# Twelve-stage network kernel: the expert gate moves from the slots to the combine, and GpSimd's and TensorE's order in the head-mix stage is changed

## The chip, the cores and the metric

The kernel runs on one core of a Trainium2 chip. A core has TensorE (PE, the matrix array), VectorE (DVE), ScalarE (ACT), GpSimd (POOL) and SyncE (SP, which here issues DMAs), each with its own queue of instructions that it works through in order. Engines wait for each other by semaphores only. The metric is the device time of one execution in microseconds; lower is better.

## The reference

A residual stream of 4096 tokens (4 x 1024) of width 128, in float32, goes through four layers. Each has the form of a "macaron": half a feed-forward block, an attention-like block, half a feed-forward block, each on the layer norm of the stream:

```
x = x + 0.5 * ffn(layernorm(x))
x = x + attn(layernorm(x))
x = x + 0.5 * ffn(layernorm(x))
```

The feed-forward blocks of layers 0 and 2 are mixtures of eight experts, of which each token uses the best two. That of layer 2 (layer 0 has GELU in place of ReLU):

```
top_vals, top_idx = top_k(logits, 2)
gating = softmax(logits where kept, else -1e30)
h = relu(einsum('td,edh->eth', xf, w1) + b1[:, None, :])
y = einsum('eth,ehd->etd', h, w2) + b2[:, None, :]
out = einsum('etd,te->td', y, gf)
```

The attention-like block of layer 0 mixes the 16 heads of each token among themselves: scores and values are taken token by token. Layers 1 and 3 have no experts.

## The kernel before, in words

The stream `x` stays in SBUF, tokens over the 128 partitions, 32 tiles of 128 tokens. A chunk is four tiles (512 tokens), so there are eight chunks. Twelve stages run one after the other. Four of them, `ffn0a`, `ffn0b`, `ffn2a` and `ffn2b`, are expert stages (`moe_stage`, line 651). What stands before an expert stage (the loading, `mix0`, `ffn1b`, `decay2`) also does the norm and the routing for it (class `Norm`, line 143): chunk by chunk it normalises the tokens (`stats`, `rstd_pow` on POOL, `apply`, `spread` on ACT), turns them (`turn`), takes the router's logits on PE (`logits`), picks the two experts on DVE (`pick`), counts on PE how many tokens went there before (`rank`), computes the gates (`grow` on POOL, `weigh` on DVE) and the row of each token and expert in a table in HBM (`place` on DVE, which writes `pos` and raises the semaphore `placed`), and POOL scatters the rows there by eight indirect DMAs a chunk (`scatter`, line 382). A row of the table `xs_rows` holds the 128 normalised values, the number of the row where the result goes, and the gate times 0.5: `XCOLS` = 130 columns.

An expert stage has two parts. First the slot loop: 72 slots of 128 rows, each with one expert. SP loads a slot into a ring of six, PE turns it (`turn`), multiplies by the first weights (`hidden`), DVE adds the bias (`bias`), ACT applies the function, PE multiplies by the second weights (`down`). DVE then makes the target rows and the gated bias (`prepare_y`), then `ys` = product times gate plus gated bias (`keep_y`), and POOL scatters `ys` to `y_rows` by an indirect DMA. Two slots lie between `hidden` and `down` of a slot. Second the combine: for each chunk the two results of each token come back by one DMA (`y_back`), DVE adds both to `x` (`combine`, line 813), and the next norm follows chunk by chunk (POOL's `rstd_pow`, DVE's `apply`, ACT's `spread`, PE's `turn`).

The head-mix stage `mix0` (`head_mix_stage`, line 851) goes tile by tile, n = 0 to 31. DVE forms the products of queries and keys (`times_keys`), PE sums them (`sum_scores`, line 893), ACT takes the exponential, and the products with the values are made by POOL for the first and third tile of a chunk (`times_values`, line 999, tile `prod_pv`), whose sums PE takes (`sum_values`, line 901), and by DVE for the other two. The order of each engine is written out by hand in these loops, and lags behind: at tile n of chunk c, what belongs to the norm of chunk c-1 is done at fixed places (`after`), and DVE's `place` and POOL's `grow` and `scatter` are for chunk c-2. The queues around the change are POOL's (lines 1009 to 1017), PE's (lines 925 to 943) and DVE's (lines 1076 to 1101), where DVE picks the experts of chunk c-1 at the head of the fourth tile, after waiting for the logits:

```
if after == 3:
    norm.pick(dve, c - 1, router.rb)
    norm.mark(dve, c - 1)
...
if after == 1:
    if c > 1:
        norm.weigh(dve, c - 2, marked=True)
        norm.place(dve, c - 2)
    norm.apply(dve, c - 1)
```

Of the kernel before, what the change touches and what calls it, by code (L numbers as in the profile page):

```python
# [21 lines left out]
P = 128  # L22
# [11 lines left out]
TOPK = 2  # L34
# [3 lines left out]
XCOLS = D + 2  # L38
# [57 lines left out]
def open_net(nc, st, ins):  # L96
# [7 lines left out]
    n.xnT = [sb("xnT0", [P, T]), sb("xnT1", [P, T])]  # L104
    n.pos = sb("pos", [P, NTT * TOPK], U32)
# [37 lines left out]
class Norm:  # L143
# [141 lines left out]
    def weigh(self, dve, c, marked=False):  # L285
# [4 lines left out]
        rows = self.xn[:, c % XRING]  # L290
# [6 lines left out]
        own.then(nc.vector.tensor_scalar(rows[:, 0, :, D + 1], self.p1[:], 0.5, None, ALU.mult))  # L297
        own.wait()
        own.then(nc.vector.tensor_scalar(rows[:, 1, :, D + 1], self.p2[:], 0.5, None, ALU.mult))
# [351 lines left out]
def moe_stage(nc, net, tag, layer, func, dest):  # L651

    with Scope(nc) as st:
        norm = Norm(nc, st, net, tag, dest, False)
        part = Part(nc, st, tag)
        RING, WRING, YRING = 6, 3, 6
# [4 lines left out]
        gb = part.sb("gated_bias", [P, 2, D])  # L661
# [5 lines left out]
        (w_kept, turned, xT_kept, hid_ready, hb_ready, hs_ready, y_ready, y_kept, row_step, bias_gated, first_added,  # L667
         combined) = (part.sem(k) for k in (
             "w1_kept", "slot_turned", "xT_kept", "hid_ready", "hb_ready", "hs_ready", "y_ready", "y_kept", "row_step",
             "bias_gated", "first_added", "combined"))  # L670
# [98 lines left out]
        def _(dve):  # L769
# [8 lines left out]
            def gate_of(i):  # L778
                return xr[:, i % RING, D + 1:D + 2]

            def prepare_y(i, at):
# [4 lines left out]
                need(dve, y_kept, i - 1)  # L786
                nc.vector.tensor_scalar(gb[:, i % 2, :], biases[:, bass.ds(at + FC, D)], gate_of(i), None,
                                        ALU.mult).then_inc(bias_gated, 1)

            def keep_y(i):  # L790
                dve.wait_ge(bias_gated, i + 1)
                dve.wait_ge(y_ready, i + 1)
                nc.vector.scalar_tensor_tensor(ys[:, i % YRING, :], ybank[i % 2][:, 0:D], gate_of(i), gb[:, i % 2, :],  # L793
                                               ALU.mult, ALU.add).then_inc(y_kept, 1)
# [8 lines left out]
            for s in range(NT + 2):  # L803
# [4 lines left out]
                if 1 <= s <= NT:  # L808
                    prepare_y(s - 1, at[(s - 1) // GROUP][(s - 1) % GROUP])
                if s >= 2:  # L810
                    keep_y(s - 2)

            def combine(c):
                x = norm.view(net.x, c)
# [36 lines left out]
def head_mix_stage(nc, net, tag, src, dest, router):  # L851


    with Scope(nc) as st:
# [31 lines left out]
        def _(pe):  # L886
# [38 lines left out]
            for n in range(-3, NTT):  # L925
# [14 lines left out]
                if n >= 0 and is_summed(n):  # L940
                    sum_values(n)
                if after == 3:
                    norm.rank(pe, c - 1)
# [1615 lines left out]
```

## Time and profile before

| | |
|---|---|
| time, median of 3 runs | 3232.03 us (3228.4 to 3240.31) |
| the profiled execution's own time | 3240.31 us |
| its span | 3238.5 us |
| PE busy | 2368.6 us (73%) |
| DVE busy | 2141.9 us (66%) |
| ACT busy | 1457.7 us (45%) |
| POOL busy | 890.0 us (27%) |
| DMA | 121.83 MB, mean 38 GB/s |

The span is that of the profiler, from the first to the last instruction; the time of the execution has a little around it. Busy shares are averages over twelve stages with different limits. A matmul's end is modelled, and PE's clock can be lowered by the chip, which shows as "granted clock" (1.00 is 2.4 GHz, 0.50 is 1.2 GHz). The stages that the change touches lie at about 30 to 134 us (routing while loading), 143 to 343 (`ffn0a`), 345 to 676 (`mix0`), 678 to 880 (`ffn0b`), 2045 to 2240 (`ffn2a`) and 2496 to 2690 us (`ffn2b`).

### The profile page before, as it was taken

To read this page: it belongs to the slowest core of one execution; us is meant where nothing else is said; L and a number is where in the kernel's file an instruction comes from. 1 tells how busy PE (TensorE), PEld (TensorE's weight loads), DVE (VectorE), ACT (ScalarE), POOL (GpSimd) and SP (SyncE) were. 2 spreads that over 40 slices of the span, in tenths; PEclk is the share of its full clock that TensorE was granted. 3 is DMA by queue.
4 is the path that set the end of the run, shared out by engine and by line. 5 is a ranking of instruction groups with operands and counts; after the bars stand their busy time and mean duration, and the time that the engine had idled before them with its cause. 6 is when DMAs were issued, how large, how long until landed. Compare 5 with 4: busy or idle time off the path is not lost. (4 is left out here: it accounts for less than half of the span.)

```text
span 3238.5 us, 45085 instructions
## 1 busy us (share of the span) xinstructions
PE 2368.6 (73%) x13728; PEld 1470.7 (45%) x13728; DVE 2141.9 (66%) x5360; ACT 1457.7 (45%) x3105; POOL 890.0 (27%) x958
## 2 busy tenths in 40 slices
PE   2397788669586899899999775793653975577774
PEld 2386677569453122222222254692543973222223
DVE  3466788646538899999998344565543666477785
ACT  2265211146433488888888622563111654132222
POOL 4544244534200100111000035342233441122320
PEclk9998888779797699999999887895775986799987
DMA  4123000012205100000000000122000230000000
GB/s 139 45 62 86 13 14 14 20 42 65 73 1 213 43 19 19 19 19 18 20 17 13 1 17 30 54 65 87 14 23 28 64 86 13 23 0 0 0 0 26
DMA packets 118266, 121.83 MB, mean 38 GB/s; under 512 B 21936, under 2 KB 101520, under 8 KB 117264
## 3 DMA queue, kind: packets, MB, share of 16 engines
q1 hardware_dynamic: 98720, 73.00, 8.0%
q0 software_dynamic: 17840, 40.68, 3.7%
q10 hardware_dynamic: 1472, 5.27, 0.5%
q8 instruction: 118, 1.93, 0.3%
q14 instruction: 116, 0.95, 0.1%
HBM read 67.36 MB, written 51.13 MB: 37 GB/s over the span
## 5 line engine op out<-in xcount | busy, mean ns | idle before, releaser
L1702 DVE TENSOR_REDUCE attn_mx<-bank 128x1 f32<-128x512 f32 x1024 | 641.0, 682 | 64.8 <-PE bank L1481 56.4
L1603 ACT ACTIVATE attn_pT<-bank 128x512 f32<-128x512 f32 x1024 | 540.1, 604 | 131.0 <-PE bank L1496 130.5
L1481 PE MATMUL bank<-attn_K,attn_Q 48*128 48x512 bf16 x1024 | 338.4, 399 | 46.8 <-DVE attn_mx L1702 28.4
L1496 PE MATMUL bank<-attn_Q,attn_K 51*128 51x512 bf16 x1024 | 333.0, 389 | 2.7 <-ACT attn_pT L1603 1.6
L1509 PE MATMUL bank<-attn_pT,attn_vb 128*32 128x512 f32 x2048 | 279.2, 617 | 20.1 <-ACT attn_pT L1603 11.8
L1481 PEld LDWEIGHTS bank<-attn_K,attn_Q 48*128 48x128 bf16 x1024 | 72.0, 94 | 376.0 <-DVE attn_mx L1702 325.7
L1662 POOL TENSOR_TENSOR attn_m_rem<-attn_m_rem,attn_m_parts 8x128 f32<-8x128 f32 x128 | 53.3, 416 | 687.8 <-ACT attn_m_parts L1616 687.8
L2323 POOL TENSOR_TENSOR mix_rS<-mix_rT,mix_S 128x512 f32<-128x512 f32 x64 | 81.5, 1277 | 291.5 <-ACT mix_gT L2303 231.3
L897 PE MATMUL bank<-mix_prod_qk,ident 128*128 128x256 f32 x512 | 120.4, 390 | 0.0
L897 PEld LDWEIGHTS bank<-mix_prod_qk,ident 128*128 128x128 f32 x512 | 100.3, 197 | 24.4 <-issue 11.2
L2259 PE MATMUL bank<-mix_rS,mix_sel 128*128 128x512 f32 x128 | 73.7, 663 | 42.2 <-POOL mix_rS L2323 42.2
L2392 DVE TENSOR_TENSOR_SCAN mix_S<-mix_decay,mix_S,mix_kv 128x512 f32<-128x512 f32 x64 | 99.7, 1557 | 3.1
L236 ACT ACTIVATE mix_norm_xn<-x,mix_norm_shift,mix_norm_rstd 128x128 f32<-128x128 f32 x64 | 26.4, 483 | 159.4 <-DVE mix_norm_shift L223 159.4
L762 POOL DMA_INDIRECT y_rows<-ffn0b_ys,ffn0b_to_row x72 | 68.6, 953 | 101.8 <-DVE ffn0b_ys L793 101.2
L762 POOL DMA_INDIRECT y_rows<-ffn0a_ys,ffn0a_to_row x72 | 68.7, 954 | 100.0 <-DVE ffn0a_ys L793 99.4
L762 POOL DMA_INDIRECT y_rows<-ffn2a_ys,ffn2a_to_row x72 | 69.0, 958 | 98.6 <-DVE ffn2a_ys L793 98.0
L762 POOL DMA_INDIRECT y_rows<-ffn2b_ys,ffn2b_to_row x72 | 69.0, 958 | 97.4 <-DVE ffn2b_ys L793 96.8
L1006 POOL TENSOR_TENSOR mix_prod_pv<-mix_prob,mix_kv 128x2048 f32<-128x2048 f32 x16 | 65.1, 4071 | 93.9 <-ACT mix_prob L964 93.9
L1509 PEld LDWEIGHTS bank<-attn_pT,attn_vb 128*32 128x32 f32 x2048 | 42.4, 108 | 104.5 <-ACT attn_pT L1603 70.3
L957 ACT ACTIVATE mix_kv<-bank 128x256 f32<-128x256 f32 x32 | 12.1, 379 | 167.6 <-PE bank L890 167.6
L1496 PEld LDWEIGHTS bank<-attn_Q,attn_K 51*128 51x128 bf16 x1024 | 71.4, 94 | 32.4 <-ACT attn_pT L1603 17.6
L451 ACT ACTIVATE xnT<-bank 128x512 f32<-128x512 f32 x64 | 38.2, 597 | 101.7 <-PE bank L404 101.7
(614 smaller groups left out, 5990.5 us busy)
## 6 DMA issues: line engine op xcount, KB each, us to landing
attn_q_parts<-attn_rope_q_parts SPq DMA_DIRECT2D x48, 128.0 KB, 2.0
attn_k_parts<-attn_rope_k_parts SPq DMA_DIRECT2D x48, 128.0 KB, 2.0
attn_Q<-attn_q_parts SPq DMA_DIRECT2D x64, 96.0 KB
attn_K<-attn_k_parts SPq DMA_DIRECT2D x64, 96.0 KB
ffn0a_x_ring<-xs_rows SPq DMA_DIRECT2D x72, 65.0 KB
ffn0b_x_ring<-xs_rows SPq DMA_DIRECT2D x72, 65.0 KB
ffn2a_x_ring<-xs_rows SPq DMA_DIRECT2D x72, 65.0 KB
ffn2b_x_ring<-xs_rows SPq DMA_DIRECT2D x72, 65.0 KB
```

What stands on the lines that cost most here:

```text
L762: nc.gpsimd.indirect_dma_start(out=net.y_rows, out_offset=bass.IndirectOffsetOnAxis(ap=to_row[:, i % YRING:i % YRING + 1], axis=0), in_=ys ...
L897: ins = nc.tensor.matmul(s_bank[n % 2][:, 0:HH], net.ident[:], prod_qk[:, n % QK, d * HH:(d + 1) * HH], start=(d == 0), stop=(d == HD - 1))
L1006: nc.gpsimd.tensor_tensor(prod_pv[:, a % 2, :].rearrange("p (t h d) -> p t h d", h=H, d=HD), bcast(p.rearrange("p t (h z) -> p t h z", z=1 ...
L1481: nc.tensor.matmul(a_bank[n % 3][:], slot(net.Q, h, 0, KROWS)[:, qt * P:(qt + 1) * P], slot(net.K, h, 0, KROWS)[:, hf * CH:(hf + 1) * CH], ...
L1496: nc.tensor.matmul(s_bank[n % 3][:], slot(net.K, h, 0, KROWS + MROWS)[:, kt * P:(kt + 1) * P], slot(net.Q, h, 0, KROWS + MROWS)[:, hf * CH ...
L1509: ins = nc.tensor.matmul(pv_bank[at:at + VCOL, :], vb[:, h, kt, :], pT[:, kt % RING, hf * CH:(hf + 1) * CH], start=(pair == 0), stop=(pair ...
L1603: nc.scalar.activation(pT[:, kt % RING, hf * CH:(hf + 1) * CH], s_bank[(n * HPB + hf) % 3][:], ACT.Exp, scale=HD ** -0.5).then_inc(exp_rea ...
L1662: nc.gpsimd.tensor_tensor(rem[:, n + 1, :], rem[:, n, :], mparts[:, h % 2, n, :], ALU.subtract).then_inc(rem_step, 1)
L1702: nc.vector.tensor_reduce(mx[:, h % 2, qt, hf:hf + 1], a_bank[n % 3][:], AX.X, ALU.max).then_inc(a_used, 1)
L2259: nc.tensor.matmul(y_bank[:], sel[:, j, :], rs[:, j % 4, :], start=(j == 0), stop=(j == HD - 1)).then_inc(y_acc, 1)
L2323: nc.gpsimd.tensor_tensor(rs[:, j % 4, :], rT[:], S_t[:, j, 0:CH], ALU.mult).then_inc(rs_ready, 1)
L2392: nc.vector.tensor_tensor_scan(S_t[:, j, 1:CH + 1], wd[:], kv[:, j % 2, :], S_t[:, j, 0:1], ALU.mult, ALU.add).then_inc(scanned, 1)
```

## The change

The gate leaves the table of rows (`XCOLS` is 129). `weigh` writes both gates of each token to a tile `gates` in SBUF. In the slot loop the gated bias is gone: `keep_y` makes the target rows and then adds the plain bias to the product, and the ring of `ys` has four places instead of six. `combine` multiplies by the gates: for each chunk eight `scalar_tensor_tensor` of 128x128 (x = y times gate + x) in place of two `tensor_tensor` of 128x512. In `mix0`, PE takes the logits after `sum_values` instead of before it, and POOL issues half of a chunk's scatters before the second `times_values` of a chunk and half after it.

```diff
@@ weigh
-        rows = self.xn[:, c % XRING]
+        gate = self.view(self.net.gates, c, TOPK)
...
-        own.then(nc.vector.tensor_scalar(rows[:, 0, :, D + 1], self.p1[:], 0.5, None, ALU.mult))
+        own.then(nc.vector.tensor_scalar(gate[:, :, 0], self.p1[:], 0.5, None, ALU.mult))
         own.wait()
-        own.then(nc.vector.tensor_scalar(rows[:, 1, :, D + 1], self.p2[:], 0.5, None, ALU.mult))
+        own.then(nc.vector.tensor_scalar(gate[:, :, 1], self.p2[:], 0.5, None, ALU.mult))
@@ moe_stage
-        RING, WRING, YRING = 6, 3, 6
+        RING, WRING, YRING = 6, 3, 4
...
-            def prepare_y(i, at):
+            def keep_y(i, at):
                 need(dve, stored[i % YRING], 16 * (i // YRING))
                 dve.wait_ge(loaded[i % RING], 16 * (i // RING + 1))
                 nc.vector.tensor_scalar(to_row[:, i % YRING:i % YRING + 1], xr[:, i % RING, D:D + 1], held[:, i:i + 1],
                                         spare[:, i:i + 1], ALU.mult, ALU.add)
-                need(dve, y_kept, i - 1)
-                nc.vector.tensor_scalar(gb[:, i % 2, :], biases[:, bass.ds(at + FC, D)], gate_of(i), None,
-                                        ALU.mult).then_inc(bias_gated, 1)
-
-            def keep_y(i):
-                dve.wait_ge(bias_gated, i + 1)
                 dve.wait_ge(y_ready, i + 1)
-                nc.vector.scalar_tensor_tensor(ys[:, i % YRING, :], ybank[i % 2][:, 0:D], gate_of(i), gb[:, i % 2, :],
-                                               ALU.mult, ALU.add).then_inc(y_kept, 1)
+                nc.vector.tensor_tensor(ys[:, i % YRING, :], ybank[i % 2][:, 0:D], biases[:, bass.ds(at + FC, D)],
+                                        ALU.add).then_inc(y_kept, 1)
...
             def combine(c):
-                x = norm.view(net.x, c)
-                y = yg[:, c % 2, :].rearrange("p (t k d) -> p k t d", t=TPC, k=TOPK)
                 dve.wait_ge(fetched[c % 2], 16 * (c // 2 + 1))
-                nc.vector.tensor_tensor(x, x, y[:, 0], ALU.add).then_inc(first_added, 1)
-                dve.wait_ge(first_added, c + 1)
-                nc.vector.tensor_tensor(x, x, y[:, 1], ALU.add).then_inc(combined, 1)
+                for k in range(TOPK):
+                    if k == 1:
+                        dve.wait_ge(first_added, c + 1)
+                    for i in range(TPC):
+                        n, at = norm.tile_at(c, i), (i * TOPK + k) * D
+                        xt = net.x[:, n * D:(n + 1) * D]
+                        ins = nc.vector.scalar_tensor_tensor(xt, yg[:, c % 2, at:at + D],
+                                                             net.gates[:, n * TOPK + k:n * TOPK + k + 1], xt,
+                                                             ALU.mult, ALU.add)
+                    ins.then_inc(combined if k else first_added, 1)
@@ head_mix_stage, TensorE
                 if after == 2:
                     pe.wait_ge(y_added, c)
                     norm.turn(pe, c - 1)
-                    norm.logits(pe, c - 1, router.rw)
                 if n >= 0 and is_summed(n):
                     sum_values(n)
+                if after == 2:
+                    norm.logits(pe, c - 1, router.rw)
@@ head_mix_stage, GpSimd
                 if c > 0:
                     norm.rstd_pow(pool, c - 1)
+                if c > 1:
+                    norm.scatter(pool, c - 2, (0, 1))
                 times_values(c * TPC + SUMMED[1])
                 if c > 1:
-                    norm.scatter(pool, c - 2)
+                    norm.scatter(pool, c - 2, (2, 3))
```

POOL's queue in `mix0`, one chunk from its first product on, before (`mix_prod_pv` is `times_values`, `mix_norm_exp` is `grow`, `mix_norm_rstd` is `rstd_pow`, `xs_rows` the scatters):

```order
L1006 TENSOR_TENSOR mix_prod_pv<-mix_prob,mix_kv 128x2048
L380 TENSOR_TENSOR mix_norm_exp<-euler,mix_norm_gap 128x4
L375 TENSOR_TENSOR mix_norm_rstd<-mix_norm_var_eps,nhalf 128x4
L1006 TENSOR_TENSOR mix_prod_pv<-mix_prob,mix_kv 128x2048
L388 DMA xs_rows<-mix_norm_xn,pos 33792x130 x8
```

and of the change:

```order
L1000 TENSOR_TENSOR mix_prod_pv<-mix_prob,mix_kv 128x2048
L381 TENSOR_TENSOR mix_norm_exp<-euler,mix_norm_gap 128x4
L376 TENSOR_TENSOR mix_norm_rstd<-mix_norm_var_eps,nhalf 128x4
L389 DMA xs_rows<-mix_norm_xn,pos 33792x129 x4
L1000 TENSOR_TENSOR mix_prod_pv<-mix_prob,mix_kv 128x2048
L389 DMA xs_rows<-mix_norm_xn,pos 33792x129 x4
```

Four of the eight scatters have moved ahead of the chunk's second product, and each of the two groups begins with a wait for `placed` of chunk c-2.

PE's queue in `mix0` at the third and fourth tile of a chunk, before (`mix_norm_xn` is `turn`, `mix_norm_xs` the logits, `mix_prod_pv` is `sum_values`, `L_wqkv` the next tile's projections, `mix_prod_qk` is `sum_scores`):

```order
L404 MATMUL bank<-ident,mix_norm_xn 128x128 x4
L411 MATMUL bank<-L_rw,mix_norm_xs 128x8 x4
L906 MATMUL bank<-mix_prod_pv,ident 128x128 x16
L890 MATMUL bank<-L_wqkv,xnT 128x512
L897 MATMUL bank<-mix_prod_qk,ident 128x256 x8
```

and of the change:

```order
L405 MATMUL bank<-ident,mix_norm_xn 128x128 x4
L899 MATMUL bank<-mix_prod_pv,ident 128x128 x16
L412 MATMUL bank<-L_rw,mix_norm_xs 128x8 x4
L883 MATMUL bank<-L_wqkv,xnT 128x512
L890 MATMUL bank<-mix_prod_qk,ident 128x256 x8
```

The logits have moved behind the sixteen sums over POOL's product.

## Rows read from the trace of the kernel before

**Rows 1.** Windows, head-mix stage: length, busy by engine, granted clock, DMA share, GB/s

```profile
485.00:520.00 35.00, 31.29 (x175) 26.63 (x174) 30.97 (x66) 6.05 (x16) 18.40 (x13) 0.95 0.05 16
520.00:555.00 35.00, 30.71 (x151) 25.87 (x150) 27.67 (x62) 5.25 (x14) 16.30 (x12) 0.81 0.04 14
...
625.00:661.00 36.00, 13.54 (x67) 12.03 (x65) 14.91 (x61) 3.47 (x8) 13.47 (x14) 0.55 0.06 20
```

**Rows 2.** DVE's waits, 345 to 640 us: whom for, total, times, longest

```profile
DVE mix_top L1042 <- PE bank L897: 17.6, 10, 3.0
...
DVE mix_norm_logits L270 <- PE bank L411: 9.2, 7, 4.0
```

**Rows 3.** Timeline, one chunk: start, us, engine, line, operation, [idle before and releaser]

```profile
501.57 4.07 POOL L1006 TENSOR_TENSOR mix_prod_pv<-mix_prob,mix_kv 128x2048 f32<-128x2048 f32 x1 [5.36 <-ACT mix_prob L964]
...
507.86 1.06 POOL L388 DMA_INDIRECT xs_rows<-mix_norm_xn,pos  x1 [2.22 <-DVE pos L321]
...
510.74 1.38 PE L411 MATMUL bank<-L_rw,mix_norm_xs 128*128 128x8 f32 x8 [0.69 <-ACT mix_norm_xs L445]
...
511.74 0.96 POOL L388 DMA_INDIRECT xs_rows<-mix_norm_xn,pos  x1 [0.30 <-issue]
...
511.97 5.12 PE L906 MATMUL bank<-mix_prod_pv,ident 128*128 128x128 f32 x32
512.16 0.19 DVE L270 COPY mix_norm_logits<-bank 128x32 f32<-128x32 f32 x1 [0.89 <-PE bank L411]
```

**Rows 4.** Timeline, the stage's last chunk

```profile
617.03 1.06 POOL L388 DMA_INDIRECT xs_rows<-mix_norm_xn,pos  x1 [2.98 <-DVE pos L321]
...
618.59 1.09 PE L404 MATMUL bank<-ident,mix_norm_xn 128*128 128x128 f32 x4 [6.05 <-issue]
...
620.37 1.88 PE L411 MATMUL bank<-L_rw,mix_norm_xs 128*128 128x8 f32 x8 [0.69 <-ACT mix_norm_xs L445]
...
622.09 6.32 PE L906 MATMUL bank<-mix_prod_pv,ident 128*128 128x128 f32 x32
...
622.28 0.19 DVE L270 COPY mix_norm_logits<-bank 128x32 f32<-128x32 f32 x1 [4.03 <-PE bank L411]
...
625.12 0.18 DVE L283 TENSOR_TENSOR mix_norm_mask<-mix_norm_one_hot 128x32 f32<-128x32 f32 x1
...
628.45 0.29 DVE L1058 TENSOR_TENSOR mix_mixed<-bank,mix_rden 128x128 f32<-128x128 f32 x1 [3.16 <-PE bank L906]
```

**Rows 5.** Timeline, the chunk without scatters

```profile
403.94 1.06 PE L411 MATMUL bank<-L_rw,mix_norm_xs 128*128 128x8 f32 x8 [0.69 <-ACT mix_norm_xs L445]
...
404.85 3.82 PE L906 MATMUL bank<-mix_prod_pv,ident 128*128 128x128 f32 x32
405.03 0.19 DVE L270 COPY mix_norm_logits<-bank 128x32 f32<-128x32 f32 x1 [1.43 <-PE bank L411]
```

**Rows 6.** Timeline, the combine and norm behind the first slot stage

```profile
309.04 0.69 DVE L817 TENSOR_TENSOR x<-x,ffn0a_y_back 128x512 f32<-128x512 f32 x1 [7.29 <-DMA ffn0a_y_back<-y_rows]
...
310.49 0.87 DVE L209 BATCH_NORM_STATS2 ffn0a_norm_moments<-x 128x6 f32<-128x128 f32 x4
...
318.83 1.48 POOL L375 TENSOR_TENSOR ffn0a_norm_rstd<-ffn0a_norm_var_eps,nhalf 128x4 f32<-128x4 f32 x1 [2.30 <-ACT ffn0a_norm_xn L236]
...
336.02 1.01 POOL L375 TENSOR_TENSOR ffn0a_norm_rstd<-ffn0a_norm_var_eps,nhalf 128x4 f32<-128x4 f32 x1 [2.02 <-ACT ffn0a_norm_xn L236]
```

**Rows 7.** DVE groups there, 309 to 343 us: busy, mean ns | idle before

```profile
L223 DVE SCALAR_TENSOR_TENSOR ffn0a_norm_shift<-ffn0a_norm_mean_var,ffn0a_norm_rstd 128x4 f32<-128x4 f32 x8 | 1.3, 163 | 4.9 <-POOL ffn0a_norm_rstd L375 4.9
```

**Rows 8.** DVE and PE groups, first slot stage's loop, 160 to 290 us

```profile
L774 DVE TENSOR_TENSOR ffn0a_h_biased<-bank,bs 128x512 f32<-128x512 f32 x61 | 42.2, 691 | 36.0 <-PE bank L711 34.9 <-ACT ffn0a_hs L754 1.1
L793 DVE SCALAR_TENSOR_TENSOR ffn0a_ys<-bank,ffn0a_x_ring,ffn0a_gated_bias 128x128 f32<-128x128 f32 x61 | 21.2, 347 | 11.1 <-PE bank L719 10.3 <-DVE ffn0a_gated_bias L787 0.6
L787 DVE TENSOR_SCALAR ffn0a_gated_bias<-bs,ffn0a_x_ring 128x128 f32 x61 | 16.9, 277 | 0.0
...
L704 PE MATMUL bank<-ident,ffn0a_x_ring 128*128 128x128 f32 x61 | 17.4, 285 | 4.6 <-DMA ffn0a_x_ring<-xs_rows 4.5
```

More of the change, by code:

```diff
@@ L37 @@
 ROWS = E * REGION
-XCOLS = D + 2
+XCOLS = D + 1
 BCOLS = FC + D
@@ L104, in open_net @@
     n.xnT = [sb("xnT0", [P, T]), sb("xnT1", [P, T])]
+    n.gates = sb("gates", [P, NTT * TOPK])
     n.pos = sb("pos", [P, NTT * TOPK], U32)
@@ L660, in moe_stage @@
         ys, to_row = part.sb("ys", [P, YRING, D]), part.sb("to_row", [P, YRING], U32)
-        gb = part.sb("gated_bias", [P, 2, D])
         yg = part.sb("y_back", [P, 2, TPC * TOPK * D])
@@ L666, in moe_stage @@
         fetched = [part.sem(f"y_fetched{n}") for n in range(2)]
[L667 to L670, printed above, removed]
+        w_kept, turned, xT_kept, hid_ready, hb_ready, hs_ready, y_ready, y_kept, row_step, first_added, combined = (
+            part.sem(k) for k in ("w1_kept", "slot_turned", "xT_kept", "hid_ready", "hb_ready", "hs_ready", "y_ready",
+                                  "y_kept", "row_step", "first_added", "combined"))
         hbank, tbank, ybank = net.bank[0:2], net.bank[2:4], net.bank[4:6]
@@ L776, in bias @@
                                         ALU.add).then_inc(hb_ready, 1)
-            def gate_of(i):
-                return xr[:, i % RING, D + 1:D + 2]
-            def prepare_y(i, at):
+            def keep_y(i, at):
                 need(dve, stored[i % YRING], 16 * (i // YRING))
@@ L807, in _ @@
                     bias(s, at[s // GROUP][s % GROUP])
-                if 1 <= s <= NT:
-                    prepare_y(s - 1, at[(s - 1) // GROUP][(s - 1) % GROUP])
                 if s >= 2:
-                    keep_y(s - 2)
+                    keep_y(s - 2, at[(s - 2) // GROUP][s % GROUP - 2])
             def combine(c):
-                x = norm.view(net.x, c)
-                y = yg[:, c % 2, :].rearrange("p (t k d) -> p k t d", t=TPC, k=TOPK)
                 dve.wait_ge(fetched[c % 2], 16 * (c // 2 + 1))
-                nc.vector.tensor_tensor(x, x, y[:, 0], ALU.add).then_inc(first_added, 1)
-                dve.wait_ge(first_added, c + 1)
-                nc.vector.tensor_tensor(x, x, y[:, 1], ALU.add).then_inc(combined, 1)
+                for k in range(TOPK):
[8 more added lines that the diff above has]
+                    ins.then_inc(combined if k else first_added, 1)
             combine(0)
```

## The prediction, made before the changed kernel ran

> **What bounds the kernel now.** The page's section 4 follows only the last steps of the last stage, so I read the stages the change touches one by one: first busy time in windows, then the waits of VectorE (DVE), then the timeline of one period in order. What to see in each:
>
> In the head-mix stage (about 345 to 661 us) both TensorE (PE) and DVE are busy about 31 of every 35 us [rows 1], so either could set the pace. The waits decide. DVE's waits there are short and each is for a PE result that itself hangs on what DVE had just done [rows 2]; they come to about 4 us in 35 (35 less 30.97). PE's busy time has modelled ends, and when its clock falls it stretches. So DVE sets the pace, and a new wait in its queue adds to the stage in full. A chunk is four tiles; there are eight.
>
> The timeline of one chunk [rows 3] gives the order on which all hangs. GpSimd (POOL) makes the product for the chunk's third tile at 501.57 (4.07 us, done 505.64). Then POOL waits 2.22 us for DVE's positions (`pos`, the event `placed`) of the chunk two back, and starts the first of eight scatters only at 507.86, the fourth at 511.74, one each 1.27 us or so. PE does the router's logits at 510.74, then the sums over that product at 511.97. DVE is at the logits' door 0.89 us early and goes on at 512.16.
>
> In a slot stage (72 slots, four such stages) DVE idles 36.0 + 11.1 us in 61 slots (a stretch of 130 us), about 0.77 us a slot, nearly all for PE [rows 8]. PE sets that pace, with 4.5 us of waits for slot loads.
>
> **The change in the head-mix stage.** Two moves meet. On POOL four of the eight scatters now stand ahead of the product, and they wait for `placed`. So the product can't start at 501.57: first scatter 507.86, fourth 511.74, 0.98 to the next instruction, product from 512.7 to 516.8. That is 11.1 us later than now. On PE the logits now stand behind the sums that need this product. PE turns the norm's rows as before, stands until 516.95 (0.15 for the event), does the sums, then the logits. Behind the sums in PE's queue stand the logits, the next qkv and scores; behind the logits DVE's pick of experts and all its later work.
>
> How fast the sums run depends on the clock. The trace shows PE idle for about 7 us nowhere in mid-stage, but in the last chunk it waited 6.05 us and then did the sums in 6.32 instead of 3.8, and DVE got the logits 1.91 us after they began instead of 1.09 [rows 4, 5]; the windows' granted clock there is 0.55, that is mostly 1.2 GHz of 2.4 [rows 1]. I take that price. Per chunk: 516.95 + 6.3 + 1.9 = 525.2 against 512.16, **13.0 us**. At full clock it would be 516.95 + 3.8 + 1.1 = 521.9, 9.7 us: these are the two ends.
>
> How many: the scatters are moved in chunks 2 to 7. Chunks 2 to 6 have the same pattern (first scatter to logits 4.0 to 4.5 us in all five): 5 x 13.0 = 65. In chunk 7 DVE reaches the first product's result late anyway, so it is counted to the next common step: first scatter 617.03, fourth 3.88 later, + 0.98 + 4.07 + 0.15 + 6.3 + 1.9 = 634.3; the pick takes 625.12 - 622.28 + 0.1 = 2.9, so the scaling starts at 637.3 instead of 628.45: 8.9 [rows 4]. Chunk 1 has no scatter to wait for, only the turned order on PE: the sums' 3.82 us come ahead of the logits, less the 0.69 us that PE would have stood waiting for ScalarE: 3.1 [rows 5]. Sum **77** (57 at full clock). The scatters themselves gain nothing: POOL is idle long enough in the stage, and the last two chunks' sixteen stand where they did. PE's later work of the chunk (qkv, scores, rank) has some 11 us until DVE needs it, and stays hidden. What could add is the clock: a chunk with granted clock 0.81 already gives DVE less to do in the same 35 us (27.67 against 30.97) [rows 1]; more idle PE may make such chunks commoner, 0 to 3 us each, up to 12.
>
> **The slot loop.** Removed: one DVE multiply by the gate in each of 4 x 72 slots, 0.277 us each, 80 us of DVE time [rows 8]. DVE idles 0.77 us a slot in front of PE results, so it only idles longer. It would help only where it lets `ys` be ready sooner, free a slot buffer and start a load: PE's waits for loads are 4.5 us in 61 slots, 5.3 in 72, 21 in four stages; that is the most. In 14 of 61 slots DVE still waits for PE ahead of `ys`, and PE has its loads in time in all but five, so I take 0 (ends -21 and 0). The new `ys` is a plain add of the same shape, 0.35 us at most. The store ring of 4 instead of 6: a slot takes 130 / 61, some 2.1 us, so DVE waits for a store over 8 us old. No row gives that store's landing time; I take it as landed, and by DVE's 0.77 us a slot of idle even 0.7 us of such a wait would be covered. The row number is computed one slot later but still ahead of `ys`. Rows of 516 instead of 520 bytes: nothing, ends included in the 21. The gates' two small writes go to another tile at the same cost.
>
> **The combine.** Each of 32 chunks now has eight multiply-adds of 128x128 for two adds of 128x512. Two adds take 310.49 - 309.04 = 1.45 us [rows 6]. The trace has no 128x128 multiply-add from SBUF. Nearest below: four statistics of 128x128 take 0.87 us, so 2 x 0.92 + 0.03 = 1.87. Above: 0.347 us each, unpipelined, as for `ys` [rows 8]: 2.8. I take the lower, +0.42, as it is the nearer in kind (back to back, same source). The first chunk pays it openly. In the other seven DVE waits 4.9 us in 8 chunks for POOL's power [rows 7], 0.6 a chunk, which covers 0.42 nearly. With friction about 1 us a stage, **4 in all**. At 2.8 it is (1.35 - 0.6) x 7 + 1.35 = 6.6 a stage, 26 in all.
>
> POOL's power takes 1.48 us when it begins under a DVE add and 1.01 when DVE is idle [rows 6]. The Trainium skill's page "SBUF — State Buffer", section "Who interferes with whom", says that a VectorE instruction with two SBUF inputs and a GpSimd instruction that reads SBUF hold each other off for a whole instruction. By it short instructions hold POOL off for less: the 0.47 us would go in about every other chunk, (1 - 1.6) x 4, so the combine would come to -2 instead of +4 (this trace agrees on the 0.47; nothing in it shows what short ones do).
>
> **The sum.** 77 + 0 + 4 = +81. The profiled execution took 3240.31 us (span 3238.5, about 2 around it): 3321 on its terms. It is the slowest of the three runs; on their median of 3232.03 the same change gives **3313**.
>
> **The rivals.**
> - Full clock (the sums run at 2.4 GHz after the wait): for it, mid-stage PE runs full speed after its short waits; against, the 6.05 us wait. 57 + 4 = 61: 3293. Chance 0.13.
> - The combine is dear or dips of the clock spread: 77 + 26, or + 12 + 4: 3325 to 3335. Chance 0.12.
> - The slot loop gains its most: 81 - 21 = 60, or with full clock 40: 3272 to 3292. For it SP waits for `ys` before nearly all loads; against, PE waits for only five of 61. Chance 0.06.
> - The moved scatters don't hold the product (so the change doesn't do what its order says), and only PE's order counts: 7 x 3.1 + 4 = 26: 3258. Against: in all six chunks the first scatter starts 6.2 to 7.0 us behind the product's start. Chance 0.04.
> - The other side: PE, not DVE, sets the mix stage's pace. For it: PE's busy 31.29 of 35 us against DVE's 30.97. Then having the logits after the sums spares PE its 0.69 us stand, 7 x 0.7 = 5, and the slot loop may add up to 21: 3232 + 4 - 5 - (0 to 21), 3210 to 3231. It decides only if DVE could stand 13 us a chunk without ending later; it has 4. Chance 0.05.
> - My forecast, 3300 to 3325: chance 0.60.
>
> **How the numbers follow.** A measurement of this kernel can tell about 0.5% (16 us) from no change. Only the other side's rival lies within it or below: 0.03 within, 0.02 below, and I add 0.02 and 0.01 for what I have not seen. Slower by over 0.5%: 0.92, same 0.05, faster 0.03. The range leaves out the two rivals that make the mix stage nearly free and half of the dearest ends: 3282 to 3338.
>
> **What would show it.** In the profile after: DVE's wait for the logits in the head-mix stage grows from 9.2 us in 7 to 70 to 90; the third tile's product begins just behind the fourth scatter; PE waits for POOL ahead of the sums; their duration says which clock held. The stage is longer by about 77 us, the slot stages' loops as long as now, each combine tail longer by 0 to 2 us, each multiply-add apart by 0.2 to 0.25 us. I am wrong if the product begins ahead of the scatters, if DVE doesn't wait for logits, or if the other three slot stages change by over 5 us each.

## The result, and the profile after

The changed kernel takes **3316.34 us** (median of 4 runs, 3311.75 to 3320.91) against 3231.19 us (4 runs, 3228.4 to 3240.31): ratio **1.0251**, 95% interval 1.0234 to 1.0267. The forecast was 3313 us with the range 3282 to 3338. The profiled execution took 3314.58 us, and its page begins:

```profile
span 3312.8 us, 44711 instructions
...
PE 2351.2 (71%) x13728; PEld 1463.8 (44%) x13728; DVE 2112.1 (64%) x5264; ACT 1459.0 (44%) x3105; POOL 883.9 (27%) x958
```

DVE is busy 30 us less than before (2141.9), PE 17 less and POOL 6 less, and yet the span is 74 us longer. Less work and more time means waiting. Where, the boundaries between stages show, read in both traces from the first instruction that belongs to each stage (its first load or its first product):

| stretch | before, ends at | after, ends at | difference of the stretch |
|---|---|---|---|
| loading, to the first slot load of `ffn0a` | 143.7 | 145.0 | +1.3 |
| `ffn0a` with its combine | 346.4 | 349.0 | +1.3 |
| `mix0` | 678.6 | 750.6 | **+69.4** |
| `ffn0b` with its combine | 885.4 | 958.1 | +0.7 |
| `ffn1a` to `ffn1b` | 2042.3 | 2111.5 | -3.5 |
| `ffn2a` with its combine | 2261.3 | 2331.8 | +1.3 |
| `decay2` | 2493.5 | 2563.2 | -0.8 |
| `ffn2b` with its combine | 2692.5 | 2766.3 | +4.1 |
| the rest | 3238.5 | 3312.8 | +0.5 |

The head-mix stage holds 69 of the 74 us, the four expert stages 7. The profiled execution of before is the slowest of its runs, so 74 stand here where the ratio makes it 81 (0.0251 x 3231) and the medians lie 85 apart; the stretches that the change hardly touches differ by up to 3.5 us, and that is how exactly such a table can be read.

One chunk of the changed kernel's timeline, the same place as [rows 3], columns as there:

```profile
489.91 0.17 DVE L322 TENSOR_SCALAR pos<-mix_norm_row_of 128x8 uint32<-128x8 f32 x1
...
490.37 1.06 POOL L389 DMA_INDIRECT xs_rows<-mix_norm_xn,pos  x1 [11.64 <-DVE pos L322]
...
494.26 0.96 POOL L389 DMA_INDIRECT xs_rows<-mix_norm_xn,pos  x1 [0.30 <-issue]
495.25 4.05 POOL L1000 TENSOR_TENSOR mix_prod_pv<-mix_prob,mix_kv 128x2048 f32<-128x2048 f32 x1
...
499.35 6.03 PE L899 MATMUL bank<-mix_prod_pv,ident 128*128 128x128 f32 x32 [6.78 <-POOL mix_prod_pv L1000]
...
505.22 0.96 PE L412 MATMUL bank<-L_rw,mix_norm_xs 128*128 128x8 f32 x8
...
506.21 0.19 DVE L271 COPY mix_norm_logits<-bank 128x32 f32<-128x32 f32 x1 [12.43 <-PE bank L412]
```

This is the order of the forecast, and all its links but the last have the size forecast: POOL stands 11.64 us for `pos` where it stood 2.22, four scatters follow, then the product, for which PE has stood 6.78 us, then the sums in 6.03 us (granted clock 0.60 from 499.0 to 505.2 us, so mostly 1.2 GHz), then the logits, and DVE has stood 12.43 us where it stood 0.89. The last link, the logits, takes 0.96 us where 1.9 was forecast. The last chunk, as in [rows 4]:

```profile
681.35 1.06 POOL L389 DMA_INDIRECT xs_rows<-mix_norm_xn,pos  x1 [13.15 <-DVE pos L322]
...
690.33 6.11 PE L899 MATMUL bank<-mix_prod_pv,ident 128*128 128x128 f32 x32 [6.33 <-POOL mix_prod_pv L1000]
...
696.28 0.96 PE L412 MATMUL bank<-L_rw,mix_norm_xs 128*128 128x8 f32 x8
...
697.27 0.19 DVE L271 COPY mix_norm_logits<-bank 128x32 f32<-128x32 f32 x1 [14.70 <-PE bank L412]
```

DVE's waits over the whole stage (345 to 720 us), which answer to [rows 2]:

```profile
DVE mix_norm_logits L271 <- PE bank L412: 81.3, 7, 14.7
DVE mix_top L1038 <- PE bank L890: 15.2, 10, 2.8
DVE x L1070 <- PE bank L915: 10.6, 7, 2.4
```

The wait for the logits grew from 9.2 to 81.3 us, by 72; the wait for the scores fell by 2.4, and that for the projection (`x`) grew from 6.6 to 10.6. One row of one view holds nearly the whole result. (Both sums for the logits are of seven chunks. The eighth, in the stage's tail, adds 5.5 us in either kernel and lies outside these windows.)

The combine behind the first slot stage, which answers to [rows 6] and [rows 7]: first two rows of the timeline, then DVE's and POOL's groups from 298 to 345 us.

```profile
308.23 2.31 DVE L809 SCALAR_TENSOR_TENSOR x<-ffn0a_y_back,gates,x 128x128 f32<-128x128 f32 x8 [6.96 <-DMA ffn0a_y_back<-y_rows]
310.58 0.87 DVE L210 BATCH_NORM_STATS2 ffn0a_norm_moments<-x 128x6 f32<-128x128 f32 x4
...
L809 DVE SCALAR_TENSOR_TENSOR x<-ffn0a_y_back,gates,x 128x128 f32<-128x128 f32 x64 | 18.2, 346 | 7.2 <-DMA ffn0a_y_back<-y_rows 7.0
...
L224 DVE SCALAR_TENSOR_TENSOR ffn0a_norm_shift<-ffn0a_norm_mean_var,ffn0a_norm_rstd 128x4 f32<-128x4 f32 x8 | 1.2, 156 | 1.4 <-POOL ffn0a_norm_rstd L376 1.4
...
L376 POOL TENSOR_TENSOR ffn0a_norm_rstd<-ffn0a_norm_var_eps,nhalf 128x4 f32<-128x4 f32 x8 | 8.1, 1016 | 28.5 <-ACT ffn0a_norm_xn L237 19.3 <-DVE ffn0a_norm_var_eps L217 9.1
```

Eight multiply-adds take 310.58 - 308.23 = 2.35 us where two adds took 1.45: +0.90 a chunk. DVE's wait for POOL's power falls from 4.9 to 1.4 us, which gives 3.5 of the 7.2 us back. POOL's power itself takes 1016 ns on average where it took 1248 before:

```profile
L375 POOL TENSOR_TENSOR ffn0a_norm_rstd<-ffn0a_norm_var_eps,nhalf 128x4 f32<-128x4 f32 x8 | 10.0, 1248 | 23.4 <-ACT ffn0a_norm_xn L236 15.0 <-DVE ffn0a_norm_var_eps L216 8.4
```

The slot loop, as in [rows 8], 160 to 290 us:

```profile
L773 DVE TENSOR_TENSOR ffn0a_h_biased<-bank,bs 128x512 f32<-128x512 f32 x62 | 42.9, 691 | 41.4 <-PE bank L710 41.0 <-ACT ffn0a_hs L753 0.5
L783 DVE TENSOR_TENSOR ffn0a_ys<-bank,bs 128x128 f32<-128x128 f32 x62 | 18.0, 291 | 17.0 <-PE bank L718 14.2
L703 PE MATMUL bank<-ident,ffn0a_x_ring 128*128 128x128 f32 x62 | 17.4, 280 | 3.3 <-DMA ffn0a_x_ring<-xs_rows 3.2
```

The multiply of the bias (16.9 us) is gone and `ys` is shorter (291 against 347 ns). DVE's idle time in front of these two groups rose from 47.1 to 58.4 us: it took more than half of what was saved. 62 slots instead of 61 fit into the same stretch.

### The profile page after: what moved, and what is told of

Same layout as the page of the kernel before. It is cut to its first block and busy times, and to the rows that moved or that the text cites. A ratio compares the mean times of both kernels' runs of the same rounds, so it can differ in the third digit from the quotient of the medians.

```text
span 3312.8 us, 44711 instructions
## 1 busy us (share of the span) xinstructions
PE 2351.2 (71%) x13728; PEld 1463.8 (44%) x13728; DVE 2112.1 (64%) x5264; ACT 1459.0 (44%) x3105; POOL 883.9 (27%) x958
## 5 line engine op out<-in xcount | busy, mean ns | idle before, releaser
L899 PE MATMUL bank<-mix_prod_pv,ident 128*128 128x128 f32 x512 | 74.0, 314 | 40.2 <-POOL mix_prod_pv L1000 40.2
L237 ACT ACTIVATE mix_norm_xn<-x,mix_norm_shift,mix_norm_rstd 128x128 f32<-128x128 f32 x64 | 26.4, 483 | 159.4 <-DVE mix_norm_shift L224 159.4
L899 PEld LDWEIGHTS bank<-mix_prod_pv,ident 128*128 128x128 f32 x512 | 72.8, 229 | 42.3 <-POOL mix_prod_pv L1000 41.8
L389 POOL DMA_INDIRECT xs_rows<-mix_norm_xn,pos x64 | 62.9, 983 | 97.8 <-DVE pos L322 81.6
```

Of the source, the lines that this page charges most:

```text
L899: ins = nc.tensor.matmul(m_bank[n % 2][:, 0:D], net.ident[:], prod_pv[:, a % 2, t * D:(t + 1) * D], start=(t == 0), stop=(t == H - 1))
```

## The experiments

Each ratio is to the kernel before, run on the same chip in the same series; the microseconds are the ratio less one, times the median of before there (3237 for the two moves, apart and together, and for the gates' part alone, 3239 for the others).

### The two moves in the head-mix stage, apart and together

Only POOL's move:

```diff
+                if c > 1:
+                    norm.scatter(pool, c - 2, (0, 1))
                 times_values(c * TPC + SUMMED[1])
                 if c > 1:
-                    norm.scatter(pool, c - 2)
+                    norm.scatter(pool, c - 2, (2, 3))
```

> The kernel before with one edit: in the head-mix stage four of a chunk's eight scatters stand ahead of GpSimd's second product. Theory (two queues in series, VectorE sets the pace): the product is still late by 11 us a chunk, but the logits go ahead of the sums, so VectorE picks the experts on time and meets the delay only at the scaling of the third tile. Sums from 516.95 to about 523 (low clock) where the scaling stands at 518.0: 5 us in each of five chunks, 4 in the last: +30 us; +15 if the sums run at full clock. Rival (the delays simply add): the product's 11.1 us a chunk appear in full, +65. Rival (GpSimd's work is off the path): within 5 us.

Measured: ratio 1.0104 (1.0077 to 1.0131), +34 us. Near the 30, far from the rivals. One chunk in its timeline:

```profile
526.98 4.57 DVE L259 TENSOR_TENSOR mix_norm_equal<-mix_norm_logits,mix_norm_top 128x32 f32<-128x32 f32 x1
527.43 4.05 POOL L1006 TENSOR_TENSOR mix_prod_pv<-mix_prob,mix_kv 128x2048 f32<-128x2048 f32 x1
...
531.53 6.30 PE L906 MATMUL bank<-mix_prod_pv,ident 128*128 128x128 f32 x32 [5.04 <-POOL mix_prod_pv L1006]
...
537.88 0.29 DVE L1060 TENSOR_TENSOR mix_mixed<-bank,mix_rden 128x128 f32<-128x128 f32 x1 [0.96 <-PE bank L906]
```

With the logits still ahead of the sums DVE picks in time (its copy of the logits is at 526.53) and meets the late sums only at the scaling (537.88), 11.35 us after that copy. Before, the copy is at 512.16 [rows 3] and the same scaling at 518.02, 5.86 us after it. That is 5.5 us in this chunk. From one chunk to the next not all of it is left: on average of five it is 39.6 us where it was 35.6 (from the sums over a chunk's first product to those of the next), 4.1 a chunk, and the whole stage is 26.4 us longer in the profiled executions, at the low end of the interval of the times. The first row is a surprise, told at the end: a 0.19 us instruction that took 4.57. It does not set the end here, since DVE still waits 0.96 us for the sums. In two of the six chunks, where the sums took only 5.24 and 5.47 us, DVE doesn't wait for them any more: there the two end together.

Only PE's move:

```diff
                     norm.turn(pe, c - 1)
-                    norm.logits(pe, c - 1, router.rw)
                 if n >= 0 and is_summed(n):
                     sum_values(n)
+                if after == 2:
+                    norm.logits(pe, c - 1, router.rw)
```

> The kernel before with one edit: in the head-mix stage TensorE takes the router's logits after the sums. Theory: GpSimd's product is ready, so VectorE waits only for the sums more, 3.1 us in the chunk without scatters, 3 to 5 in five chunks, 2.4 in the last: +25 us (20 to 30). Rival (TensorE sets the pace): spared 0.7 us a chunk, -5 to 0.

Measured: ratio 1.0096 (1.0074 to 1.0117), +31 us, just above the range named. Its waits from 345 to 700 us, DVE's and then PE's:

```profile
DVE mix_norm_logits L270 <- PE bank L411: 33.1, 8, 7.7
DVE mix_top L1043 <- PE bank L897: 22.7, 10, 4.2
DVE x L1075 <- PE bank L922: 13.4, 7, 2.4
...
PE bank L915 <- DVE mix_mixed L1059: 44.1, 8, 6.6
```

and what follows such a wait of PE at the head of a chunk:

```profile
499.56 1.11 PE L915 MATMUL bank<-ident,mix_mixed 128*128 128x128 f32 x4 [6.28 <-DVE mix_mixed L1059]
...
503.34 2.07 PE L922 MATMUL bank<-L_wfc,mix_mixT 128*128 128x128 f32 x8 [0.96 <-ACT mix_mixT L970]
505.21 5.44 PE L897 MATMUL bank<-mix_prod_qk,ident 128*128 128x256 f32 x16
```

In the kernel before, the three rows of DVE are 14.7 (8 times, the stage's tail counted in), 17.6 and 6.6 us. So the logits' wait grew by 18 us, as the sums ahead of them say. Another 12 us stand in the next two rows, and DVE's wait for the sums themselves is 3.6 us shorter: 27 in all, where the stage is 26 us longer. With the logits late, PE idles in one stretch of 6.3 us before the chunk's head, and then works at the lower clock (L922 in 2.07 us where it takes 1.16 at full clock, L897 in 5.44 where it takes 3.62). That the price of an idle stretch shows again at a second place was in no expectation.

Both moves, the gates as before:

> The kernel before with both moves in the head-mix stage and the gates as before. Theory: the product's wait comes ahead of the sums and the sums ahead of the logits, so they stand in series ahead of VectorE's pick: +70 us (65 to 80), clearly more than the two alone together (about 55). Rival (the gates' edits carry part of the slowdown, the stage's trace hides it): under +60, with the rest in the run of the gates alone.

Measured: ratio 1.0214 (1.0187 to 1.0241), +69 us, the size expected. DVE waits 82.3 us for the logits (7 times) and PE 40.2 us for the product, both as in the changed kernel. Whether the two cost more together than alone, the times can't tell: alone they come to 65 us, and each of the three intervals reaches 7 to 9 us to either side. The traces can. The stage is measured as in the table above, and the step from chunk to chunk is the mean of five, between the sums over the chunks' first products:

| kernel | head-mix stage | from chunk to chunk |
|---|---|---|
| before | 332.2 | 35.6 |
| POOL's move | 358.6 (+26.4) | 39.6 (+4.1) |
| PE's move | 358.3 (+26.1) | 40.4 (+4.8) |
| both | 403.5 (+71.3) | 47.9 (+12.3) |

So the second half of the expectation held as well: together they cost 19 us more in the stage than the two alone, 3.4 us a chunk. (In the two kernels further on that have only the gates' edits the stage takes 330.8 us, and 326.8 in the next one, so the table is good to some 5 us.) Each move alone leaves DVE a way around. With only POOL's, DVE picks the experts while PE stands; with only PE's, the product is there in time. With both, the late product stands ahead of the sums, the sums ahead of the logits, and DVE stands until the last of them is done.

### Is it the scatters or what they wait for?

The four scatters ahead of the product are those left over from the chunk before, whose positions have long been there:

```diff
+                if c > 2:
+                    norm.scatter(pool, c - 3, (2, 3))
                 times_values(c * TPC + SUMMED[1])
                 if c > 1:
-                    norm.scatter(pool, c - 2)
+                    norm.scatter(pool, c - 2, (0, 1))
+            norm.scatter(pool, NCH - 3, (2, 3))
```

> The kernel before with one edit: in the head-mix stage the four scatters ahead of GpSimd's second product are those left over from the chunk before (c-3, second half), so the same number of scatters stands there but their positions have long been made. Theory (the wait for the positions costs, not the scatters' own time): four scatters from about 496.3 end at 501.4, where the product starts now at 501.57: 0 (-3 to +3). Rival (GpSimd's time for the scatters costs): 5 us later a chunk, +15 to +30.

Measured: ratio 1.0002 (0.9985 to 1.0018): nothing. POOL's rows of one chunk:

```profile
496.09 1.06 POOL L388 DMA_INDIRECT xs_rows<-mix_norm_xn,pos  x1 [0.18 <-issue]
...
501.27 4.07 POOL L1006 TENSOR_TENSOR mix_prod_pv<-mix_prob,mix_kv 128x2048 f32<-128x2048 f32 x1 [0.32 <-ACT mix_prob L964]
...
507.54 1.01 POOL L388 DMA_INDIRECT xs_rows<-mix_norm_xn,pos  x1 [2.20 <-DVE pos L321]
```

The same number of scatters stands ahead of the product, and the product still waits for ACT, not for them. POOL idled 5.36 us there [rows 3], and four scatters of 1.27 fit in. So POOL's 34 us are the wait for `placed` that the change brings ahead of the product. The scatters' own time there costs nothing that shows (the interval allows 6 us at most).

### The clock

The forecast took the sums and the logits at the lower clock, as the price of PE's long wait. To take the idle stretch away without moving anything, thirty small products that nobody reads fill PE's wait, in the changed kernel, chunks 2 to 7:

```diff
                     norm.turn(pe, c - 1)
+                    if c > 1:
+                        for k in range(30):
+                            nc.tensor.matmul(norm.rbank[:, 384:512], net.ident[:], net.tri[:], start=True, stop=True)
                 if n >= 0 and is_summed(n):
                     sum_values(n)
```

> The kernel after with 30 matmuls of constants into an unused part of a bank on TensorE, between the turned rows and the sums of chunks 2 to 7, where it now stands 6.8 us; they take about 7. Theory (the wait costs twice: as time and as clock): the sums run at 3.7 instead of 6.0 to 6.3 us and the logits at full clock, -2.3 us in each of six chunks, and the head of the next chunk is sooner: -12 to -20 against after, so +61 to +69 against before. Rival (the clock is not the wait's doing): as after, +81, or more by the fill's own length.

Measured: ratio 1.0231 (1.0199 to 1.0262), +75 us, between the two theories. PE's timeline in one chunk:

```profile
495.01 6.86 PE L934 MATMUL bank<-tri,ident 128*128 128x128 f32 x60
501.98 3.84 PE L899 MATMUL bank<-mix_prod_pv,ident 128*128 128x128 f32 x32
505.65 0.96 PE L412 MATMUL bank<-L_rw,mix_norm_xs 128*128 128x8 f32 x8
...
518.34 1.11 PE L908 MATMUL bank<-ident,mix_mixed 128*128 128x128 f32 x4 [6.28 <-DVE mix_mixed L1057]
...
522.12 2.07 PE L915 MATMUL bank<-L_wfc,mix_mixT 128*128 128x128 f32 x8 [0.96 <-ACT mix_mixT L966]
523.99 5.39 PE L890 MATMUL bank<-mix_prod_qk,ident 128*128 128x256 f32 x16
```

The theory's first half holds: with PE busy through the wait the sums take 3.84 us (3.74 in the last of the six chunks) in place of 5.7 to 6.3. The run of PE's move alone bears it out from the other side: the same order of PE without the long wait, and the sums take 3.74 us in all five middle chunks. But a long wait is not the only thing that slows them. In the kernel before, with the logits ahead of them, the same sums took 5.44, 5.34, 5.12, 6.56 and 3.82 us in the five middle chunks, behind stands of 0.8 to 0.9 and 0.7 us. One of them, with a granted clock of 0.56 from 549.9 to 556.5 us:

```profile
547.16 0.63 PE L404 MATMUL bank<-ident,mix_norm_xn 128*128 128x128 f32 x4 [0.89 <-issue]
548.48 1.57 PE L411 MATMUL bank<-L_rw,mix_norm_xs 128*128 128x8 f32 x8 [0.69 <-ACT mix_norm_xs L445]
549.90 6.56 PE L906 MATMUL bank<-mix_prod_pv,ident 128*128 128x128 f32 x32
```

There DVE had its logits already and waited for these sums in one of the five chunks only, 0.46 us. So the change found these sums slow and off DVE's path, and left them slow and on it. What slows them in the kernel before (the short stands, or the eight small products of the logits between them) was not told apart.

With the wait filled, the next idle stretch, 6.28 us before the chunk's head, brings the lower clock down on what follows. The changed kernel has that stretch too (6.27 us), but there the clock is back sooner:

```profile
521.68 1.16 PE L915 MATMUL bank<-L_wfc,mix_mixT 128*128 128x128 f32 x8 [0.96 <-ACT mix_mixT L963]
522.67 3.62 PE L890 MATMUL bank<-mix_prod_qk,ident 128*128 128x256 f32 x16
```

The windows say the same in one number each: from 515 to 530 us (length, busy by engine, granted clock, DMA share, GB/s) with the fill

```profile
515.00:530.00 15.00, 10.70 (x38) 8.20 (x39) 9.34 (x20) 1.15 (x3) 4.45 (x3) 0.58 0.00 0
```

and without it

```profile
515.00:530.00 15.00, 11.15 (x63) 9.05 (x64) 11.48 (x22) 1.15 (x3) 3.99 (x3) 0.80 0.00 0
```

DVE's waits from 345 to 720 us, with the fill, balance it:

```profile
DVE mix_norm_logits L271 <- PE bank L412: 69.6, 7, 14.3
DVE mix_top L1041 <- PE bank L890: 23.1, 10, 4.8
DVE x L1073 <- PE bank L915: 13.3, 7, 2.4
```

11.7 us less for the logits, 7.9 + 2.7 = 10.6 more for the scores and the projection. In the profiled executions that is nearly nothing (spans 3312.5 and 3312.8); by the ratios the fill gives 6 us of the 81 back, and their intervals overlap. From chunk to chunk it is 47.4 us with the fill and 47.6 without. So DVE waits about as long as before, at another place.

### The gates' part alone, and what in it costs

The changed kernel with both moves of the head-mix stage undone:

> The kernel after with both moves in the head-mix stage undone: only the gates' edits are left. From the two traces: the four slot stages are 1.3, 0.7, 1.3 and 4.0 us longer, that is +7 us (3 to 14); combine tails 3.4 us longer each, slot loops some 2 us shorter each. Rival (the removed multiply pays after all once the waits of the mix stage are gone): -5 to -15. Rival (the moves explain only the trace's 70 us, and the gates the rest of the 85 us between the medians): +14 or more.

Measured: ratio 1.0026 (1.0014 to 1.0038), +8.4 us. With the 69 of both moves that is 77.7, against 81 for the whole by its ratio: the two halves of the change add up.

To part the combine from the slot loop, the same kernel with the combine as it was (two adds of 128x512), which leaves the gates out altogether:

```diff
-                for k in range(TOPK):
-                    if k == 1:
-                        dve.wait_ge(first_added, c + 1)
...
+                nc.vector.tensor_tensor(x, x, y[:, 0], ALU.add).then_inc(first_added, 1)
+                dve.wait_ge(first_added, c + 1)
+                nc.vector.tensor_tensor(x, x, y[:, 1], ALU.add).then_inc(combined, 1)
```

> The kernel with only the gates' edits, but the combine adds both results by two plain adds of 128x512 as before and leaves the multiplication by the gates out. It tells apart what the slot loop gives from what the combine takes. Theory: four tails shorter by 3.4 us against the gates alone (+8.4), so -5 against before (-9 to -2). Rival (the combine's price is hidden by GpSimd's power and the gates' cost lies in the slot loop or in the table's rows of 516 bytes): +5 to +9.

Measured: ratio 0.9980 (0.9965 to 0.9995), -6.5 us. So the slot loops gain 6 to 7 us (the interval reaches from 1.6 to 11 us), and the eight multiply-adds cost the 15 between this and the kernel above, with some 6 us of doubt, as both ratios have an interval. One of DVE's groups behind its combine, 298 to 345 us:

```profile
L224 DVE SCALAR_TENSOR_TENSOR ffn0a_norm_shift<-ffn0a_norm_mean_var,ffn0a_norm_rstd 128x4 f32<-128x4 f32 x8 | 1.3, 164 | 4.9 <-POOL ffn0a_norm_rstd L376 4.9
```

The wait for the power is back at 4.9 us, to the tenth that of before.

### Something better than before?

In the tail of `mix0`, POOL makes the last chunk's `rstd_pow` behind all eight scatters of the chunk before it, and DVE stands for it. The kernel before with that power between the two halves of the scatters:

```diff
             norm.grow(pool, NCH - 2)
-            norm.scatter(pool, NCH - 2)
-            norm.all_pool(pool, NCH - 1)
+            norm.scatter(pool, NCH - 2, (0, 1))
+            norm.rstd_pow(pool, NCH - 1)
+            norm.scatter(pool, NCH - 2, (2, 3))
+            norm.grow(pool, NCH - 1)
+            norm.scatter(pool, NCH - 1)
```

> The kernel before with one edit behind the head-mix stage's loop: GpSimd makes the power for the last chunk's norm between the two halves of the scatters of the chunk before, not behind all eight. In the trace of before VectorE waits 6.85 us there. Theory: the power starts 5.1 us earlier, behind the fourth scatter at 641.4 and not at 646.25: -4 to -5 us, and the last chunk's eight scatters still end the stage. Rival (the scatters that end the stage are only moved, GpSimd's own sum is the same): 0.

Measured: ratio 0.9985 (0.9971 to 1.0000), -5 us. The interval touches 1, so the time alone doesn't prove it; the traces show the place. First before, then this kernel:

```profile
646.25 1.04 POOL L375 TENSOR_TENSOR mix_norm_rstd<-mix_norm_var_eps,nhalf 128x4 f32<-128x4 f32 x1
647.32 0.16 DVE L223 SCALAR_TENSOR_TENSOR mix_norm_shift<-mix_norm_mean_var,mix_norm_rstd 128x4 f32<-128x4 f32 x1 [6.85 <-POOL mix_norm_rstd L375]
```

```profile
639.05 1.04 POOL L375 TENSOR_TENSOR mix_norm_rstd<-mix_norm_var_eps,nhalf 128x4 f32<-128x4 f32 x1
640.13 0.16 DVE L223 SCALAR_TENSOR_TENSOR mix_norm_shift<-mix_norm_mean_var,mix_norm_rstd 128x4 f32<-128x4 f32 x1 [1.81 <-POOL mix_norm_rstd L375]
```

The wait falls from 6.85 to 1.81 us, by 5.0, and the time probably by as much. Here, too, half of a chunk's scatters change places with a small piece of POOL's work, but this time the piece that DVE needs moves ahead of them.

## Why the prediction was right, and where it was not

- **The pace of the head-mix stage.** DVE sets it, and a new wait in its queue adds in full: held. Waits of DVE for the logits +72 us, stage +69. The rival that PE sets the pace fell, and so did the one that only PE's order counts: alone, each move costs 26 of the 71 us that both cost in the stage.
- **The chain from POOL's scatters to DVE's pick.** First scatter to DVE's copy of the logits was worked out as 17.3 us (525.2 less 507.86) and took 506.21 - 490.37 = 15.8. Product start, sums and wait of PE lay within 0.3 us each of the working. The mis-sized link is the logits: the forecast had 1.9 us until DVE got them, as in the last chunk of before [rows 4], but there they ran ahead of the sums. Now they run behind 6 us of work, and the clock is back at full (1.00 from 505.2 to 507.0 us): 0.96 us, and 0.99 from their start to DVE's copy. From position to position of one chunk to the next it is 47.6 us against 35.6, 12.05 in place of 13.0; five chunks 60 in place of 65. The last chunk cost 7.4 in place of 8.9: first scatter to scaling took 700.14 - 681.35 = 18.79 us, before 628.45 - 617.03 = 11.42 [rows 4]. Chunk 1 cost 2.6 in place of 3.1: DVE waits 4.05 us for its logits where it waited 1.43 [rows 5]. The three come to 70, the stage grew by 69.4.
- **The clock.** The size held for the sums: 5.7 to 6.3 us in six chunks, 3.73 elsewhere. For the logits it did not. The reason given was too narrow, though. The prediction took the slow sums of the last chunk for the price of the 6.05 us stand, and said in a rival that PE runs at full speed behind its short waits in mid-stage. The trace of before had the same sums slow in four of the five middle chunks, behind stands of under 1 us. For the changed kernel the reason holds (with PE's move alone the sums take 3.74 us, with the wait filled 3.84). With POOL's move alone, where the logits stay ahead, the sums take 5.2 to 6.7 us, about as long as before without the wait. The stage came out at 69, between the forecast's 77 and 57 at full clock.
- **The scatters gain nothing, only their wait costs:** held, by the run with old scatters.
- **The combine: mis-sized.** Forecast +0.42 a chunk and 4 us in all; measured +0.90 a chunk and 3.4 us in the first stage (33.1 us in place of 29.7 from the first combine to ACT's last normalised tile). Over the four stages what follows the first combine is 12.5 us longer; the two runs of the gates' part lie 15 apart. The nearest row I chose, the statistics, was the wrong neighbour: they have one input from SBUF and follow each other every 0.22 us; the multiply-adds have two and take 346 ns each, one every 0.28 us. Whether the second input makes the difference was not tested. The dear end of the range, 2.8 us for eight, was as wrong in the other direction. The cover by POOL's wait was read rightly: 3.5 of the 4.9 us went.
- **The power under short instructions.** From the Trainium skill's "SBUF — State Buffer", section "Who interferes with whom", the prediction worked out that POOL's power would get its full speed back. The trace agrees: 1016 ns on average, where it was 1248. The saving is 8 x 0.23 us, and it shows in DVE's smaller wait; but the forecast of -2 us for the combine by that rule fell, since it rested on the same 1.87 us for the eight.
- **The slot loop: mis-sized.** Forecast 0 with an end at -21; it gains 5 to 7 us in four stages. In the first stage the first load to the first combine takes 163.2 us where it took 165.3; PE's waits for loads are 3.2 us where they were 4.5. So PE's waits for loads explain 1.3 of those 2.1 us. Summed over the four stages this stretch is 5.2 us shorter, and the run with the old combine is 6.5 us faster than before. Which part does it (`ys` sooner, the missing multiply, shorter rows, the shorter ring) was not told apart.
- **The sum.** 77 + 0 + 4 = 81 was forecast; by the parts it is 69 + 15 - 6.5 = 77.5, by the ratio of the whole 81, by the medians 85. The terms missed by -8 (head mix), -6.5 (slot loops) and +11 (combine), and the total hides that: it came out close partly because errors of both signs met.
- **Dips of the clock spreading over the stage.** Feared at up to 12 us, nearly absent in the changed kernel: DVE's waits for the scores fell from 17.6 to 15.2 us and those for the projection rose from 6.6 to 10.6. They are real where PE's order changed alone (12 us), so this term belonged in the expectation of that run.

## What to carry to other kernels

In an in-order queue the price of an instruction moved forward is that of the event it waits for: the same four scatters ahead of the same product cost 34 us behind a fresh event and nothing behind an old one. Two moves that cost 26 us each can cost 71 together, when each alone leaves the engine that sets the pace something to do meanwhile. Behind a stand of PE, reckon with slower work as well as with the wait, but look first whether that work was slow before; and filling a stand gives nothing back if the work behind the next one gets slower by as much. One large vector instruction split into small ones has a price for each, to be taken from a row of the same operation with as many inputs.

## What the runs showed of the hardware that was not expected

- **The clock comes back within the burst.** After a stand of 6.8 us PE's sums ran mostly at 1.2 GHz (granted clock 0.60), and the logits right behind them already at 2.4 GHz (1.00; 0.96 us, where it is 1.88 in [rows 4], behind a stand of 6.05 us and the turn of the rows alone). Where PE then stood again, 6.27 us, the first products were slow (L883 in 1.92 us for 1.02) and the scores behind them not; with the wait before filled, they were slow for longer (5.39 us for 3.62). So work behind the same stand stays slow for longer in one kernel than in the other. And in the kernel before, four of the five middle chunks have slow sums behind stands of under 1 us and the logits, while PE's move alone, with a stand of 0.9 us and no logits ahead, has them at full speed (3.74 us, granted clock 1.00 from 523.5 to 527.5). What decides that was not settled.
- **A small DVE instruction can stand for a whole POOL instruction.** In the kernel with only POOL's move, DVE's comparison of 128x32 with both inputs in SBUF took 4.55 to 4.57 us in five of the six chunks and 3.29 in the last, where it takes 0.19 otherwise; each time it ended within 0.1 us of POOL's product. "SBUF — State Buffer" of the Trainium skill, section "Who interferes with whom", says that a DVE instruction with two SBUF inputs and a GpSimd instruction that reads SBUF contend for a shared pair of ports, and that this pair is an exclusive lock. The trace agrees, for the whole of POOL's instruction: 527.43 + 4.05 = 531.48, and the comparison ends at 531.55. It began 0.45 us ahead of the product's recorded start, which stays unexplained. Here the stand lay inside the wait for the sums, or ended with it. With the sums at full clock (3.8 us, to 535.4) DVE's own queue would end later, at about 536.9, and the stand would be on the path (worked out, not run). The changed kernel is free of it, since DVE then waits for the logits behind the product.
- **Eight multiply-adds of 128x128 from SBUF take 2.31 us**, 346 ns each with 0.28 us from one to the next, against 0.69 us for one add of 128x512. "Perfetto Trace Analysis" of the Trainium skill, section "Optimizing Scalar/DVE Operations", puts the overhead of a DVE instruction on SBUF at about 60 ns. An estimate from that figure gives 0.36 us for six more instructions; here they cost 0.90, and the measurement decides.
